# Weight preparation at both ends of the second attention stage, moved between turns and queues

## The diff under test

The barrier on all weights is dissolved. VectorE makes the lower halves inside its turn 1 of the second attention, the bias rows there too, and the output bias row in turn 2; a bias row that was computed once for each of two partitions is now computed for 33 partitions at once. Four of the eight paddings are issued by ScalarE. SyncE waits for two paddings before it loads rows, and for the others before tile 2. Ahead of the barrier ScalarE splits three experts in place of five and VectorE one in place of two, the others follow in turns of the experts stage; the weights of experts 5 and 6 are requested there as well. The table for Gelu is loaded ahead of the barrier.

```diff
@@ second_attention, sync
-            table.pad_queues(sp, route, mix)
+            table.pad_queues(sp, route, mix, range(N_EXP // 2))
             for u in range(4):
                 sp.wait_ge(queued[u], 8 * n_seq)
-            sp.wait_ge(table.padded[0], 16)
-            sp.wait_ge(table.padded[1], 16 * (N_EXP - 1))
+            sp.wait_ge(table.padded[0], 16 * table.FIRST_PADS)
             sp.wait_ge(table.table_ready, 3)
-            sp.wait_ge(weights_ready, 1)
+            sp.wait_ge(split_step, SPLIT)
             for j in range(2):
                 table.load_rows(sp, route, j, j)
-            for e in range(mix.EARLY):
-                sp.wait_ge(mix.lo_ready, 3 * e + 3)
-                mix.load(sp, A, mix.STAGES + e)
@@ second_attention, scalar
-            act.wait_ge(weights_ready, 1)
+            act.wait_ge(zeroed, ZEROED)
...
-            for e in range(mix.STAGES):
+            for e in range(mix.EARLY_HIGH):
                 mix.split_high(nc, act, e)
+            table.pad_queues(act, route, mix, range(N_EXP // 2, N_EXP))
+            nc.scalar.activation(mix.warm[:], half_pow[:], ACT.Gelu)
@@ second_attention, vector: what stood ahead of the turns is now in steps of them
+            def lower_halves(s, u):      # six scalar_tensor_tensor, as before
+            def bias_rows(s, u):
...
                 for i in range(2):
                     c = slice(i * HALF, (i + 1) * HALF)
-                    nc.vector.tensor_tensor(given.qk_b[r:r + 1, c], bank_w[i][r:r + 1, 0:HALF], given.qk_b[r:r + 1, c], ALU.add
+                    nc.vector.tensor_tensor(given.qk_b[64:97, c], bank_st[0][64:97, i, 0:HALF], given.qk_b[64:97, c], ALU.add
                                             ).then_inc(split_step, 1)
...
+            def out_bias_row(s, u):
...
             def turn(run):
                 run(first_stats, 0)
                 run(first_moments, 0)
+                run(lower_halves, 1)
...
                 run(z_low, 1)
+                run(bias_rows, 1)
+                run(out_bias_row, 2)
@@ second_attention, tensor
-            for r in (64, 96):
-                for i in range(2):
-                    c = slice(i * HALF, (i + 1) * HALF)
-                    mm(bank_w[i][r:r + 1, 0:HALF], ln1_b[:, 1:2], given.qk[:, 0, c], True, False)
-                    mm(bank_w[i][r:r + 1, 0:HALF], ln1_b[0:DB, 3:4], given.qk[0:DB, 1, c], False, True)
+            for i in range(2):
+                c = slice(i * HALF, (i + 1) * HALF)
+                mm(bank_st[0][64:97, i, 0:HALF], ln1_b[:, 1:2].to_broadcast([P, 33]), given.qk[:, 0, c], True, False)
+                mm(bank_st[0][64:97, i, 0:HALF], ln1_b[0:DB, 3:4].to_broadcast([DB, 33]), given.qk[0:DB, 1, c], False, True)
...
-            pe.wait_ge(weights_ready, 1)
+            pe.wait_ge(zeroed, ZEROED)
+            def out_bias(s, u):          # first step of turn 1
+                pe.wait_ge(bv_ready, 2)
+                pe.wait_ge(split_step, SPLIT)
+                mm(bank_o[64:65, 0:D], bv[:, 0:1], w_p[:, 0, :], True, False)
+                mm(bank_o[64:65, 0:D], bv[0:DB, 1:2], w_p[0:DB, 1, :], False, True).then_inc(out_bias_made, 1)
@@ Mixture
-    EARLY = 2
+    EARLY = 1
+    EARLY_HIGH = 3
@@ TileTable
-    def pad_queues(self, sp, route, mix):
-        sp.wait_ge(self.end_ready, 1)
-        for e in range(N_EXP):
-            end = sp.value_load(...)
-            sp.dma_start(...).then_inc(self.padded[min(e, 1)], 16)
+    FIRST_PADS = 2
+    def pad_queues(self, eng, route, mix, experts):
+        eng.wait_ge(self.end_ready, 1)
+        for e in experts:
+            end = eng.value_load(...)
+            eng.dma_start(...).then_inc(self.padded[int(e >= self.FIRST_PADS)], 16)
@@ experts, sync
+                if isinstance(j, int) and j == 2:
+                    sp.wait_ge(table.padded[1], 16 * (N_EXP - table.FIRST_PADS))
...
-                if isinstance(e, int) and mix.STAGES + mix.EARLY <= e < N_EXP:
+                if isinstance(e, int) and mix.STAGES <= e < N_EXP:
                     sp.wait_ge(mix.lo_ready, 3 * (e - mix.STAGES) + 3)
                     mix.load(sp, A, e)
@@ experts, scalar
-            nc.scalar.activation(warm[:], half_pow[:], ACT.Gelu)
...
-                if isinstance(e, int) and mix.STAGES <= e < N_EXP:
+                if isinstance(e, int) and mix.EARLY_HIGH <= e < N_EXP:
                     mix.split_high(nc, act, e)
```

More of the change, by code:

```diff
@@ L767, in load @@
         load_split(sp, done, self.g, A["L0_ffn_gate_w"], N_EXP)
-        for r in (64, 96):
-            sp.dma_start(self.qk_b[r:r + 1, :], A["qk_dup_b"]).then_inc(done, 16)
+        sp.dma_start(self.qk_b[64:97, :], A["qk_dup_b"].partition_broadcast(33)).then_inc(done, 16)
         sp.dma_start(self.p_b[64:65, :], A["L0_ffn_proj_b"]).then_inc(done, 16)
@@ L782, in load @@
         sp.dma_start(route.running[:], A["queue_start"].partition_broadcast(P)).then_inc(done, 16)
-    LOADS = 16 * (6 + 5 + 3 + 2 + 12 + 3)
+    LOADS = 16 * (6 + 5 + 2 + 2 + 12 + 3)
 def second_attention(nc, A, h_all, ident, ident16, ones_rows, half_pow, pairs, given, route, mix, table, sb, sem, n_seq):
@@ L875, in second_attention @@
     out_bias_made = sem("b_out_bias_made")
+    out_row_ready = sem("b_out_row_ready")
     split_step = sem("b_split_step")
-    weights_ready = sem("b_weights_ready")
+    begun = sem("b_begun")
+    ZEROED, SPLIT = 15, 15
     consts_ready = sem("b_consts_ready")
@@ L1058, in _ @@
             pool.wait_ge(given.loaded, given.LOADS)
-            pool.wait_ge(tokens_ready, 2)
+            pool.wait_ge(tokens_ready, 1)
             pool.wait_ge(consts_ready, CONSTS)
@@ L1202, in _ @@
             dve.wait_ge(gain_ready, 4)
[L1205 to L1209, removed]
+            nc.vector.tensor_scalar(tokens[:], given.token_rows[:], 0.5, -float(TILE), ALU.mult, ALU.add).then_inc(tokens_ready, 1)
@@ new lines, in _ @@
+            dve.wait_ge(zeroed, ZEROED)
+            nc.vector.memset(stats1[0][:], 0.0).then_inc(begun, 1)
+            dve.wait_ge(begun, 1)
+            def lower_halves(s, u):
+                if not isinstance(s, int) or s > 0:
+                    return
+                n_hi = 0
+                for w, st, gain in ((w_qk, given.qk, gain1), (w_v, given.v, gain1), (w_g, given.g, gain2)):
+                    for i, (lo, hi, n) in enumerate(((w.a_lo, w.a_hi, P), (w.b_lo, w.b_hi, P if w is w_g else DB))):
+                        n_hi += 1
+                        dve.wait_ge(hi_ready, n_hi)
+                        nc.vector.scalar_tensor_tensor(lo[0:n, :], st[0:n, i, :], gain[0:n, i:i + 1], hi[0:n, :],
+                                                       ALU.mult, ALU.subtract).then_inc(split_step, 1)
@@ L1210, in _ @@
+            def bias_rows(s, u):
+                if not isinstance(s, int) or s > 0:
+                    return
+                dve.wait_ge(bv_made, 1)
+                nc.vector.tensor_tensor(bv[:, 0:1], bank_e[:, 0:1], given.bv[:, 0:1], ALU.add).then_inc(bv_ready, 1)
+                nc.vector.tensor_tensor(bv[0:DB, 1:2], bank_e[0:DB, 1:2], given.bv[0:DB, 1:2], ALU.add).then_inc(bv_ready, 1)
+                dve.wait_ge(bias_made, 1)
                 for i in range(2):
                     c = slice(i * HALF, (i + 1) * HALF)
-                    nc.vector.tensor_tensor(given.qk_b[r:r + 1, c], bank_w[i][r:r + 1, 0:HALF], given.qk_b[r:r + 1, c], ALU.add
+                    nc.vector.tensor_tensor(given.qk_b[64:97, c], bank_st[0][64:97, i, 0:HALF], given.qk_b[64:97, c], ALU.add
@@ L1213, in _ @@
                                             ).then_inc(split_step, 1)
[L1214 to L1240, removed]
@@ L1241, in _ @@
-            dve.wait_ge(split_step, 21)
-            nc.vector.memset(stats1[0][:], 0.0).then_inc(weights_ready, 1)
-            dve.wait_ge(weights_ready, 1)
+                nc.vector.tensor_scalar(bg[:], bank_o[0:33, 0:N_EXP], W_SCALE, None, ALU.mult).then_inc(split_step, 1)
+                dve.wait_ge(split_step, 9)
+                nc.vector.tensor_scalar(bqk_hi[64:97, :], given.qk_b[64:97, :], W_SCALE, None, ALU.mult).then_inc(split_step, 1)
+                nc.vector.tensor_copy(bg_hi[:], bg[:]).then_inc(split_step, 1)
@@ new lines, in bias_rows @@
+                dve.wait_ge(split_step, 11)
+                nc.vector.tensor_copy(w_qk.b_lo[64:65, :], bqk_hi[64:65, :]).then_inc(split_step, 1)
+                nc.vector.scalar_tensor_tensor(w_qk.b_lo[96:97, :], given.qk_b[96:97, :], W_SCALE, bqk_hi[96:97, :], ALU.mult,
+                                               ALU.subtract).then_inc(split_step, 1)
+                nc.vector.tensor_copy(bias_g[0:1, :], bg_hi[0:1, :]).then_inc(split_step, 1)
+                nc.vector.tensor_tensor(bias_g[32:33, :], bg[32:33, :], bg_hi[32:33, :], ALU.subtract).then_inc(split_step, 1)
@@ new lines, in out_bias_row @@
+            def out_bias_row(s, u):
+                if not isinstance(s, int) or s > 0:
+                    return
```

(60 more changed lines are left out.)

## What the kernel has to compute

```python
x = x + attention(layer_norm(x, ln1_g, ln1_b), qkv_w, qkv_b, proj_w, proj_b)   # 12 heads of 16
xn = layer_norm(x, ln2_g, ln2_b)
top_logits, top_idx = top_k(xn @ gate_w, 2)                                    # of 8 experts
gates = softmax(top_logits)                                                    # spread over 8 columns
h = gelu(einsum('td,edh->teh', xn, w1) + b1)                                   # 192 -> 768
y = einsum('teh,ehd->ted', h, w2) + b2                                         # 768 -> 192
x = x + einsum('ted,te->td', y, gates)
```

## Where the time went without the edit

| what | value |
|---|---|
| median of 3 runs | 1928.78 us |
| the profiled execution's own time, its span | 1930.94 us, 1929.1 us |
| busy share of the span: TensorE (PE), VectorE, ScalarE, GpSimd | 91%, 74%, 74%, 53% |
| VectorE, six lower halves of the second attention's weights (L1233) | 799.56 to 802.4 us |
| TensorE, output bias (L1408, L1409) | 1.52 us |
| ScalarE, high parts of one expert (L1644 to L1646) | 2.7 us |
| VectorE, low parts of one expert (L1652 to L1656) | 3.1 us |

### Profiler output for the unedited kernel

One profiled execution on the slowest core, in us unless ns is written; L12 is line 12 of the kernel. 1 busy time (PEld: TensorE's weight loads), 2 busy tenths in 40 slices (PEclk: granted clock), 3 DMA queues, 4 the chain that ended last, 5 costly groups with the idle time before them and its releaser, 6 DMA issues. The chain is left out here.

```text
span 1929.1 us, 75204 instructions
## 1 busy us (share of the span) xinstructions
PE 1759.5 (91%) x24428; PEld 1579.5 (82%) x24429; DVE 1418.3 (74%) x3947; ACT 1437.1 (74%) x4036; POOL 1025.4 (53%) x1891
## 2 busy tenths in 40 slices
PE   2999999999999999699999999999379999999992
PEld 2899999999999999478888888877268999999992
DVE  5788888888888887588888888898565555555551
ACT  2777777777777777388888888888567777777781
POOL 4444444444444442137777777777624455555552
PEclk7999999999999999799999999999689999999996
DMA  4111111111111110501121111111244434443345
GB/s 115 30 25 27 29 24 24 24 27 29 25 24 24 27 29 7 124 7 53 56 72 64 37 35 39 35 37 38 74 118 62 63 58 58 61 61 59 59 61 148
DMA packets 89821, 94.99 MB, mean 49 GB/s; under 512 B 21133, under 2 KB 80763, under 8 KB 89599
## 3 DMA queue, kind: packets, MB, share of 16 engines
q0 software_dynamic: 35808, 45.77, 13.1%
q1 hardware_dynamic: 53823, 44.29, 8.6%
q10 hardware_dynamic: 64, 3.15, 0.5%
HBM read 58.18 MB, written 41.28 MB: 52 GB/s over the span
## 5 line engine op out<-in xcount | busy, mean ns | idle before, releaser
L1873 POOL DMA_INDIRECT total<-y_out,dest x142 | 228.4, 1608 | 242.3 <-DVE y_out L1973 176.0
L1948 DVE TENSOR_TENSOR h_lo<-hf,h_hi 128x256 f16<-128x256 f32 x426 | 174.0, 423 | 157.8 <-ACT h_hi L1904 155.3
L1994 PE MATMUL banks<-c_xt,h_all 128*128 128x256 f16 x2130 | 281.7, 275 | 3.3 <-ACT hf L1910 1.9
L1910 ACT ACTIVATE hf<-banks,b 128x256 f32<-128x256 f32 x426 | 202.2, 475 | 101.5 <-PE banks L1994 43.6
L404 ACT ACTIVATE prob<-banks,low 128x128 f32<-128x128 f32 x768 | 220.3, 382 | 36.0 <-DVE low L539 36.0
L1994 PEld LDWEIGHTS banks<-c_xt,h_all 128*128 x2130 | 205.0, 99 | 23.9 <-issue 4.2
L1994 PE MATMUL banks<-w_hi,h_hi 128*128 x852 | 210.9, 248 | 2.3 <-issue 0.9
L1994 PE MATMUL banks<-w_lo,h_hi 128*128 x852 | 210.4, 247 | 0.0
L1994 PE MATMUL banks<-w_hi,h_lo 128*128 x852 | 210.4, 247 | 0.0
L1131 ACT ACTIVATE u_prob<-banks,u_low 128x128 f32<-128x128 f32 x768 | 205.8, 416 | 0.3 <-DVE u_low L1276 0.3
L625 PE MATMUL banks<-xt_hi,w_qk_a_hi 128*128 128x128 f16 x768 | 169.4, 221 | 4.1 <-DVE xt_c L527 4.1
(11 more groups left out here) (324 smaller groups left out, 6651.2 us busy)
## 6 DMA issues: line engine op xcount, KB each, us to landing
u_stage<-x_queue SPq DMA_DIRECT2D x71, 197.0 KB
total<-h_all SPq DMA_DIRECT2D x64, 96.0 KB
raw_w<-in_L_ffn_w SPq DMA_DIRECT2D x8, 576.0 KB, 12.4
raw_w<-in_L_ffn_w SPq DMA_DIRECT2D x11, 384.0 KB, 10.6
raw_w<-in_L_ffn_w SPq DMA_DIRECT2D x22, 192.0 KB, 11.0
total<-y_out,dest POOLq DMA_INDIRECT x142, 3.5
x_queue<-u_rows,u_slot_now POOLq DMA_INDIRECT x128, 2.7
x_queue<-padding SPq DMA_DIRECT2D x8, 197.0 KB, 4.2
```

Source lines behind the costliest of these rows:

```text
L1873: nc.gpsimd.indirect_dma_start(out=route.total, out_offset=bass.IndirectOffsetOnAxis(ap=dest[u][:, a:a + 1].bitcast(U32), axis=0), in_=y_o ...
L1910: nc.scalar.activation(hf[c][:], bank_h[(HC * u + c) % DEPTH][:, 0:TILE], ACT.Gelu, bias=mix.b1[:, bass.ds(expert[u] * HC + c, 1)], scale= ...
L1948: nc.vector.tensor_tensor(h_lo[c][:], hf[c][:], h_hi[c][:], ALU.subtract).then_inc(h_lo_ready, 1)
L1994: return nc.tensor.matmul(dst, lhsT, rhs, start=start, stop=stop, **k)
```

## On the chip

The edit saved 0.92% of the run time.

The changed kernel takes 1912.11 us (median of 4 runs, 1909.71 to 1913.84), against 1929.99 us for the kernel before in the same job (4 runs, 1927.04 to 1931.93): a ratio of 0.9908, 95% interval 0.989 to 0.9926, so 17.9 us less. The profiled execution took 1909.71 us with a span of 1907.9 us.

A forecast was written before the change was run, and what follows sets the result against it. Both ends of the second attention stage were taken to wait for preparation, not the stage's own work: 1928.8 - 8.5 (start) - 11.9 (end) + 5 (given back) = 1913.4 us; predicted 1913.5 us, between 1908 and 1921.

The forecast's parts named there:

- The start, forecast at 8.5 us: Start of second attention: bias product with half its passes, bias rows done at about 798.4, first projection at about 800, 8.5 us earlier.
- The end, 11.9 us up to the barrier: End of second attention: four paddings on SyncE, two waited for, one expert less on VectorE; experts start at about 1395.8, 11.9 us earlier.
- The 5 us given back: Experts stage: 5 us of the gain lost to splits moved into the first turns and expert 5's weights requested behind the barrier.
- ScalarE's two late splits: First turns of the experts: ScalarE splits two more experts, 2.7 us each, where it was busy for 9.34 of 10 us.
- VectorE's one: First turns of the experts: VectorE splits one more expert there, 3.1 us.
- the late request of expert 5's weights: Experts stage: expert 5's weights are asked for only behind the barrier, part of the 5 us given back.
- The way to slower: Late expert weights stall ScalarE 7 us or more for each of three experts, saturated DMA eats first gain: about 1934 us; slower 0.05.

## Review

### Why the prediction was right, and which terms were mis-sized

The forecast was 1913.5 us, within 1908 to 1921; the kernel took 1912.11 us. The main cause of the gain is the start of the second attention, whose bias rows and lower halves no longer stand one behind the other ahead of the first sequence. With that start alone put back the kernel took 1923.67 us against 1911.32 us on the same chip: 12.4 of 18.4 us. The end of that stage makes the other 6.1 us. With the end alone put back the kernel stayed 15.5 us below the one before, so in either order the start is the larger part.

Part of the closeness is luck. The forecast added up to 15.4 us less than before, and 17.9 us were measured; the kernel before ran 1.2 us slower beside the changed one (1929.99 us) than the forecast assumed (1928.8 us), which hides half of that. By the kernel with the old start, the forecast took 8.5 us for a start that is worth 12.4 us, and 6.9 us (11.9 less 5) for an end that is worth 6.1 us.

- **The start, forecast at 8.5 us.** The mechanism was right. The forecast had the bias rows done at about 798.4 and the first projection at about 800; they were done at 797.2 and the projection ran at 798.79, 14.6 us behind the last step of the first attention in place of 24.0, so 9.4 us. The bias product was to take half of 5.95 us and took 3.11 us. The term was still too small for the whole kernel: 12.4 us are lost when the start is put back.
- **What that term left out** is that the old order has TensorE's bias product on the path, and TensorE's granted clock (1.00 is 2.4 GHz, 0.50 is 1.2 GHz) is not the same there in every execution. The product took 5.95 us in the profile before (clock 1.00 from 785 to 795) and 10.19 us in the kernel with the old start and the new end (clock 0.50 from 787 to 792), and the first projection moved with it, from 24.0 to 28.2 us behind the last step of the first attention. With the new start the product took from 3.11 to 4.43 us, and the first projection stood at 14.6 us in all five profiles: VectorE is busy until about 793 with other work and does not notice. One profile of each kernel shows this; whether the other executions of the kernel with the old start ran the product as slowly is not known. If they did and those of the kernel before did not, up to 4.2 of the 12.4 us would be the clock's, and the end alone would be worth up to that much more than 6.1 us. The Trainium skill's page "TensorE: Matmul & The Clock Gate", section "What's actually happening", has the low clock as the default that activity releases, and calls the point of change variable from run to run. The traces agree on the second, with passes of the same product at about 480 ns and at up to 847 ns, and not on the first: in the slow execution TensorE was busy without a pause from 784.4 to 794.5, and the clock, once it had fallen there, stayed at 0.50.
- **Order or width?** The forecast mixed both. With the two bias rows computed apart again but left in turn 1 the first projection was at 18.1 us, so in this profile the order alone gives 5.9 of the 9.4 us; that kernel took 1914.47 us.
- **The end, 11.9 us up to the barrier.** From the moment that the queue ends are known, the first work behind the barrier came after 22.6 us before and after 11.1 us now: 11.5 us. SyncE and VectorE arrive 0.2 us apart (1383.69 and 1383.47), as forecast (0.3 us). The forecast had SyncE wait for two paddings; behind its paddings its longest wait ahead of the row requests is now 1.0 us, for the last scatter of routed rows to land (1.9 us in the second profile of the changed kernel), where it was 3.7 us for paddings.
- **The 5 us given back: right in kind, but by another path.** By the whole kernels the end is worth 6.1 us alone, so 5.4 of the 11.5 us are given back. On top of the new start it is worth some 3 to 4 us (ratios of 0.9922 without it, 0.9908 and 0.9901 with it), so more is given back there; these intervals overlap, so the difference is not certain. The forecast named ScalarE's two late splits, VectorE's one, and the late request of expert 5's weights. The trace names TensorE's wait for rows, on which the last two bear. TensorE starts tile 0 1.3 us behind the first work after the barrier, against 0.2 us before. Tile 2's rows are requested 3 us later than before, because VectorE has one expert more to lower, and take 7.67 us (9.64 us in the second profile of the changed kernel) while the DMA engines are busy for 98% of the time, mostly with weights. TensorE stands idle for 4.24 us there (6.51 us in the second). That the weights are what holds the rows up is argued from this share, and no run moved them alone. ScalarE's late splits do not show as a cost: in the first 60 us of the experts TensorE waited 2.2 us for ScalarE (1.4 us in the second profile), and 3.2 us in the kernel before. They were not put back alone.
- **What of the end pays.** With only the paddings put back, the kernel took 1918.07 us, no less than the 1917.31 us with the whole end put back. The rest of the new end then starts tile 0 4.5 us sooner behind the queue ends (17.4 against 21.9 us) and tile 2 3.0 us later (34.3 against 31.3 us). With only the weight requests and the low parts of expert 1 put back it was 1915.36 us. By these medians the late requests pay only when the rows are early too, but their intervals overlap that of the changed kernel. The profiles say the same: from the queue ends to the last output are 506.0 us with the old end, 507.0 us with the old paddings, 503.4 us with the old weight requests, and 500.1 and 502.8 us in the changed kernel. The Trainium skill's page "DMA: Bandwidth & Descriptors", section "Issuing engines are not separate DMA queues", says that issuing from several engines saves only the issuer's time, as all transfers run on the same 16 engines. The trace agrees on the issuer's time: SyncE's issuing fell from 8.38 to 4.69 us, 3.7 of the 6.2 us by which the rows are requested sooner than with the paddings put back. The other 2.5 us lie between the last issue and the rows' request, where SyncE no longer waits for eight landings.
- **The way to slower** was that late weights stall ScalarE by 7 us per expert and saturated transfers eat the first gain. TensorE did wait at tile 2, but for rows, and 4.24 and 6.51 us in the two profiles. The transfers at a share of 1.04 beside the first sequences (795 to 805) did not eat the first gain: from the first projection to the queue ends are 575.3 and 578.1 us in the two profiles of the changed kernel, against 576.5 us before.

Two things stay open. The kernel with only the start changed gained 15.5 us, more than the 10.1 us by which its queue ends came sooner; 4.2 us appear in its experts stage, whose code is that of the kernel before. The profile of the kernel before places 2.2 us of these: GpSimd's scatter of tile 1's output took 3.94 us in place of 1.83 us, the request of tile 6's rows stood behind it, and TensorE waited for the rows:

```profile
1441.22 3.94 POOL L1873 DMA_INDIRECT total<-y_out,dest  x1 [4.19 <-DMA total<-y_out,dest]
...
1451.34 0.52 PE L2005 MATMUL banks<-ident,u_stage 128*128 128x128 f16 x6 [2.18 <-DMA u_stage<-x_queue]
```

The kernel with only the start put back has the same pair (3.63 and 2.21 us), so 2.2 of its 12.4 us may be this and not the start's own work; why the scatter takes longer is not known. And the two changed profiles differ by 2.9 us on their way to the queue ends with equal code, so differences of 2 to 3 us between single profiles here carry no verdict.

### What to carry to other kernels

Work that must be done once ahead of a pipeline belongs into its first turns, at the place where its first reader stands, and the engine that computes it earlier should have slack before the one that reads it: that took a TensorE product with an uncertain clock off the path. Where a stage starts with loads of its own, cut the issuing queue's work ahead of them first (the paddings here), and ask what the work that moved behind the barrier will meet there: here VectorE's extra expert stood ahead of the gates that free a buffer, and the small transfer that then gated TensorE ran beside large ones that were not urgent.

### What the runs showed of the hardware that was not expected

- The same fp32 product of 16 passes of 384 columns took 5.95, 7.55 and 10.19 us in three executions, the last with a granted clock that fell to 0.50 within 2 us of the start of the product and stayed there to its end, with TensorE busy throughout. In the 5 us or so ahead of that product TensorE had been busy for 2.3 us (779 to 784), and for 2.4 us (782 to 787) in the kernel before, where the clock stayed at 1.00, so what it did just before does not tell the two apart.
- A row transfer of 197 KB took 7.67 and 9.64 us from issue to landing beside the weights of three experts; before the change, with a similar request at 1412.30, TensorE did not wait for it at 1417.27.
- In both profiles with the old start, GpSimd's third scatter instruction of the experts stage (the first of tile 1) took 3.94 and 3.63 us, and in all six with the new start 1.83 us or less; its code is the same. Nothing here tells why.
